# Edge-count blocks in bf16 and node rows split into three bf16 parts, in a two-layer graph kernel

### What is the reference?

```python
def layer0(x, src, dst, edge_attr):              # N = 12500 nodes, F = 96, E = 400000 edges, dst sorted
    msg = relu(x[src] + edge_attr @ We + be)      # edge_attr has 32 features
    h = x + segment_sum(msg, dst, N)
    h = relu(h @ W1 + b1) @ W2 + b2
    h = (h - mean(h, 0)) * rsqrt(var(h, 0) + 1e-5) * gamma + beta
    return relu(h)

def layer1(x, src, dst):                          # two hops, self loops added to the edges
    deg = segment_sum(1, dst, N) + 1
    norm = rsqrt(deg[src]) * rsqrt(deg[dst])
    for _ in range(2):
        x = segment_sum(norm * x[src], dst, N)
    return x

x = layernorm(x + layer0(x, src, dst, edge_attr))
x = layernorm(x + layer1(x, src, dst))
```

### What does the change do?

Counts are stored as bf16, both in the staging tile and in DRAM. The node rows are split before each hop into a bf16 part, the bf16 part of the rest, and the bf16 part of what then remains; a block's product is one matmul of 288 columns for the three parts, which VectorE adds up afterwards. The blocks and part of the split rows lie in what was `xs`, the other parts in `wide`. Since bf16 holds whole numbers exactly to 256, each visit's product has one column more that sums the counts, ScalarE copies it, and if any sum is 256 or more the hops go over all edges by gathers. The words that steer the hops are therefore set after the first stage.

```diff
@@ -70,6 +70,14 @@
     SUBS = DENSE * P // SUBN
     SUBW = WINDOWS * SUBN
     HALF = SUBW // 2
+    KEYS = SUBW + 2
+    MOST = 256.0
+    PARTS = 3
+    XF = PARTS * F
+    EARLY = 16
+    CHUNK = 8
+    NCH = -(-WINDOWS // CHUNK)
+    ORDER = [*range(EARLY // CHUNK, NCH), *range(EARLY // CHUNK)]
     PER = 3
     LOWS = 1
     TV = PER * RING
@@ -81,7 +89,7 @@
     DIV = 1024
     assert LOWS < PER and SUBW < 512 and WINDOWS % 2 == 0 and SUBS + TV <= DIV and TV % HOTS == 0 and VISITS - SUBS < PAIRS
 
-    a_dram = nc.dram_tensor("counts_scratch", (P, 2, SUBS + TV, HALF), F32, kind="Internal").ap()
+    a_dram = nc.dram_tensor("counts_scratch", (P, 2, SUBS + TV, HALF), BF16, kind="Internal").ap()
     cnt_dram = nc.dram_tensor("pairs_scratch", (CG * P,), F32, kind="Internal").ap()
     x1_dram = nc.dram_tensor("x1_scratch", (WINDOWS * P, F), F32, kind="Internal").ap()
     xb_dram = nc.dram_tensor("xb_scratch", (WINDOWS * P, F), F32, kind="Internal").ap()
...
@@ -152,17 +160,16 @@
         src_c, dst_c = (wide[:, i * C2:(i + 1) * C2] for i in range(2))
         src_ci, dst_ci = src_c.bitcast(I32), dst_c.bitcast(I32)
         at = 2 * C2
-        stage_a = wide[:, at:at + HOTS * SUBW].rearrange("p (s h c) -> p s h c", s=HOTS, h=2)
-        at += HOTS * SUBW
-        key_hot = wide[:, at:at + HOTS * SUBW].bitcast(BF16)
-        at += HOTS * SUBW
+        stage_a = wide[:, at:at + HOTS * HALF].bitcast(BF16).rearrange("p (s h c) -> p s h c", s=HOTS, h=2)
+        at += HOTS * HALF
+        key_hot = wide[:, at:at + HOTS * KEYS].bitcast(BF16)
+        at += HOTS * KEYS
         low_hot = wide[:, at:at + HOTS * P].bitcast(BF16)
         at += HOTS * P
         key_no = wide[:, at:at + SUBW // 2].bitcast(F16)
-        assert at + SUBW // 2 <= 4 * RING * SUPER and HOTS * SUBW % 2 == 0
-
-        blocks = [wide[:, h * (P // SUBN) * HALF:(h + 1) * (P // SUBN) * HALF].rearrange("p (n v) -> p n v", v=WINDOWS // 2) for h in range(2)]
-        assert 2 * (P // SUBN) * HALF <= 4 * RING * SUPER
+        at += SUBW // 2
+        most_hot = wide[:, at:at + -(-VISITS // 2)].bitcast(BF16)[:, 0:VISITS]
+        assert at + -(-VISITS // 2) <= 4 * RING * SUPER
         src_all = sb("src_all", [P, SUPERS * G], U32)
         dst_all = sb("dst_all", [P, SUPERS * G])
         span_f = sb("span_f", [ROWS, RING, 2])
@@ -170,6 +177,29 @@
         span_w = sb("span_w", [ROWS, RING, 2], I32)
         span = sb("span", [1, TURNS * SPAN], I32)
         xs = sb("xs", [P, WINDOWS * F])
+        xs16 = xs[:, :].bitcast(BF16)
+        BLOCK = P * WINDOWS // 2
+        blocks = [xs16[:, h * BLOCK:(h + 1) * BLOCK].rearrange("p (n v) -> p n v", v=WINDOWS // 2) for h in range(2)]
+        parts_early = xs16[:, 2 * BLOCK:2 * BLOCK + EARLY * XF]
+        parts_late = wide[:, :].bitcast(BF16)[:, 0:(WINDOWS - EARLY) * XF]
+        assert 2 * BLOCK + EARLY * XF <= 2 * WINDOWS * F and (WINDOWS - EARLY) * XF <= 8 * RING * SUPER and EARLY % CHUNK == 0
+        dense_sum = sb("dense_sum", [P, F])
+        most_seen = sb("most_seen", [P, 2])
+
+        def parts_of(v, n=1):
+
+            tile, at = (parts_early, v) if v < EARLY else (parts_late, v - EARLY)
+            return tile[:, at * XF:(at + n) * XF]
+
+        def part_of(n, k):
+
+            v = ORDER[n] * CHUNK
+            return parts_of(v, min(CHUNK, WINDOWS - v)).rearrange("p (w k f) -> p w k f", k=PARTS, f=F)[:, :, k, :]
+
+        def windows_in(n):
+
+            v = ORDER[n] * CHUNK
+            return v, min(CHUNK, WINDOWS - v)
         agg = sb("agg", [P, WINDOWS * FD])
         dis = sb("dis", [P, WINDOWS])
         inv = sb("inv", [P, WINDOWS])
...
@@ -630,8 +677,8 @@
                 pe.wait_ge(pair_hot, v + 1)
                 for c in range(2):
                     at = slot * 2 + c
-                    mm = nc.tensor.matmul(count_ps[:, bass.ds(to, SUBW)], low_hot[:, at * P:(at + 1) * P],
-                                          key_hot[:, at * SUBW:(at + 1) * SUBW], start=False, stop=(c == 1), skip_group_check=True)
+                    mm = nc.tensor.matmul(count_ps[:, bass.ds(to, SUBW + 1)], low_hot[:, at * P:(at + 1) * P],
+                                          key_hot[:, at * KEYS:at * KEYS + SUBW + 1], start=False, stop=(c == 1), skip_group_check=True)
                 mm.then_inc(visit_done, 1)
 
             pe_windows = [[pe.alloc_register(f"pe_{n}{s}") for n in ("first", "last")] for s in range(RING)]
@@ -660,6 +707,8 @@
                 turn(t, False)
             turn(TURNS - 1, True)
 
+            pe.wait_ge(s_most, 2)
+            nc.tensor.matmul(bank[0][:, 0:1], ones[:, :], most_seen[:, 1:2], start=True, stop=True).then_inc(s_bad, 1)
 
             def turn_h(j, nw):
                 pe.wait_ge(m_h, j + 1)
@@ -722,8 +771,7 @@
                             pe.wait_ge(dense_acc, w + dense_n * h + 1)
                         if i == 0:
                             pe.wait_ge(block_in[half], (w + dense_n * h) * 16 + 16)
-                        mm = nc.tensor.matmul(bank[5][:, 0:F], blocks[half][:, :, i],
-                                              xs3[:, v, :], start=(v == 0), stop=(v == WINDOWS - 1))
+                        mm = nc.tensor.matmul(bank[5][:, 0:XF], blocks[half][:, :, i], parts_of(v), start=(v == 0), stop=(v == WINDOWS - 1))
                         if i == WINDOWS // 2 - 1:
                             mm.then_inc(block_used[half], 1)
                     if hi == WINDOWS:
...
@@ -809,7 +857,8 @@
                 act.wait_ge(visit_done, v + (HOTS + 1))
                 at = turn_of(act, act_from, par * 512, 512)
                 nc.scalar.copy(stage_a[:, slot, :, :].rearrange("p h (d v) -> p h d v", d=SUBN),
-                               count_ps[:, bass.ds(at, SUBW)].rearrange("p (d h v) -> p h d v", d=SUBN, h=2)).then_inc(visit_copied, 1)
+                               count_ps[:, bass.ds(at, SUBW)].rearrange("p (d h v) -> p h d v", d=SUBN, h=2))
+                nc.scalar.copy(most_hot[:, bass.ds(v, 1)], count_ps[:, bass.ds(at + SUBW, 1)]).then_inc(visit_copied, 1)
 
             def turn(t, last):
 
@@ -898,6 +947,22 @@
             scale(GROUPS - 1, 0, LAST)
             ln_root(NORMS)
 
+            act.wait_ge(ln, (NORMS + 1) * CH + 1)
+            for h in range(2):
+                for n in range(NCH + 2):
+                    if n < NCH:
+                        v, nw = windows_in(n)
+                        if h == 0 and v < EARLY:
+                            act.wait_ge(s_x1, 16 * (NORMS + 1))
+                        if h == 1:
+                            act.wait_ge(s_scaled, v // NORM + 1)
+                        nc.scalar.copy(part_of(n, 0), agg3[:, v:v + nw, 0:F]).then_inc(part_hi, 1)
+                    if 1 <= n < NCH + 1:
+                        act.wait_ge(rest_one, NCH * h + n)
+                        nc.scalar.copy(part_of(n - 1, 1), rest_of(n - 1)).then_inc(part_mid, 1)
+                    if n >= 2:
+                        act.wait_ge(rest_two, NCH * h + n - 1)
+                        nc.scalar.copy(part_of(n - 2, 2), rest_of(n - 2)).then_inc(part_low, 1)
 
             def store_out(i, w, nw, rows_of=P):
                 hold(act, s_res, i + 1)
...
@@ -1121,13 +1188,15 @@
 
             nc.vector.tensor_tensor(ctl_f[:, 3:4], ctl_f[:, 7:8], turns_f, ALU.min).then_inc(s_ctlf, 1)
             nc.vector.tensor_tensor(ctl_f[:, 4:5], ctl_f[:, 8:9], dense_n_f, ALU.min).then_inc(s_ctlf, 1)
-            dve.wait_ge(s_ctlf, 10)
-            nc.vector.tensor_copy(ctl[:, :], ctl_f[:, 0:5]).then_inc(s_ctl, 1)
+            nc.vector.memset(ctl_f[:, 10:15], 0.0).then_inc(s_ctlf, 1)
+            dve.wait_ge(s_ctlf, 11)
+            nc.vector.memset(ctl_f[:, 11:12], float(TURNS)).then_inc(s_ctlf, 1)
+            dve.wait_ge(s_ctlf, 12)
+            nc.vector.tensor_tensor(ctl_f[:, 0:5], ctl_f[:, 0:5], ctl_f[:, 10:15], ALU.subtract).then_inc(s_ctlf, 1)
             dve.wait_ge(s_spand, 64)
             dve.wait_ge(s_zero, 5)
             dve.wait_ge(s_vis, VIS)
             dve.wait_ge(idx_taken, 2 * RING * G + 1)
-            first_turn, hop_turns, dense_n, dense_1, dense_2 = control(dve)
             dve_turn = dve.alloc_register("dve_turn")
             dve_win = dve.alloc_register("dve_win")
             dve_after = dve.alloc_register("dve_after")
...
@@ -1248,6 +1318,19 @@
             turn(TURNS - 1, True)
             dve.wait_ge(acc_done, SUPERS + 2)
 
+            dve.wait_ge(visit_copied, VISITS + 1)
+            nc.vector.tensor_reduce(most_seen[:, 0:1], most_hot, AX_X, ALU.max).then_inc(s_most, 1)
+            dve.wait_ge(s_most, 1)
+            nc.vector.tensor_scalar(most_seen[:, 1:2], most_seen[:, 0:1], MOST, None, ALU.is_ge).then_inc(s_most, 1)
+            dve.wait_ge(s_bad, 1)
+            nc.vector.tensor_scalar(ctl_f[:, 9:10], bank[0][0:1, 0:1], 0.0, None, ALU.is_equal).then_inc(s_ctlf, 1)
+            dve.wait_ge(s_ctlf, 14)
```

(64 more changed lines are left out.)

### What does the profiler show before the change?

One profiled execution on the slowest core, in us unless ns is written; L12 is line 12 of the kernel. 1 busy time (PEld: TensorE's weight loads), 2 busy tenths in 40 slices (PEclk: granted clock), 3 DMA queues, 4 the chain that ended last, 5 costly groups with the idle time before them and its releaser, 6 DMA issues. The chain is left out here.

```text
span 8938.0 us, 181807 instructions
## 1 busy us (share of the span) xinstructions
PE 7452.5 (83%) x36037; PEld 6160.8 (69%) x36038; DVE 3917.5 (44%) x11728; ACT 2265.8 (25%) x5781; POOL 5804.6 (65%) x5896
## 2 busy tenths in 40 slices
PE   4777777777777777777749999999998999999995
PEld 2444444444444445444529999999998999999995
DVE  6666666666666666666671122222221122222224
ACT  2555555455544544444430000000000000000000
POOL 3777777677777767776704477677774477666772
PEclk7888888788888878888875556566665575555665
DMA  3233333333333433444423334333434343343433
GB/s 85 63 74 80 87 89 91 91 97 99 100 99 100 104 102 103 104 105 104 106 75 139 139 122 136 121 130 129 134 124 137 129 144 129 122 136 123 138 123 86
DMA packets 649684, 982.65 MB, mean 110 GB/s; under 512 B 200713, under 2 KB 538652, under 8 KB 632781
## 3 DMA queue, kind: packets, MB, share of 16 engines
q1 hardware_dynamic: 448180, 682.09, 22.2%
q0 software_dynamic: 188000, 289.14, 15.1%
q10 hardware_dynamic: 12722, 4.80, 0.2%
HBM read 751.67 MB, written 223.87 MB: 109 GB/s over the span
## 5 line engine op out<-in xcount | busy, mean ns | idle before, releaser
L513 POOL DMA_INDIRECT rows<-xb_scratch,idx x3125 | 3095.8, 991 | 1264.2 <-issue 900.0
L513 POOL DMA_INDIRECT rows<-g_scratch,idx x2750 | 2697.0, 981 | 1621.8 <-issue 974.1
L725 PE MATMUL count_ps<-xs,wide 128*128 128x96 f32 x12152 | 2774.0, 414 | 138.9 <-DVE agg L1350 85.3
L725 PEld LDWEIGHTS count_ps<-xs,wide 128*128 128x128 f32 x12152 | 2718.3, 314 | 152.8 <-issue 98.6
L1168 DVE SCALAR_TENSOR_TENSOR hot<-dst_all,base,node 128x640 f32<-128x640 f32 x1405 | 1222.4, 883 | 1444.3 <-issue 1440.4
L1185 DVE TENSOR_TENSOR agg<-agg,bank 128x97 f32 (+3 forms) x1175 | 321.3, 273 | 3022.9 <-PE bank L561 2926.2
L633 PE MATMUL count_ps<-wide 128*128 128x392 bf16 x3750 | 1113.5, 385 | 399.7 <-DVE wide L1157 371.0
L561 PE MATMUL bank<-rows,hot 128*128 128x96 f32 x6820 | 1441.2, 395 | 0.4 <-DMA rows<-g_scratch,idx 0.4
L1157 DVE TENSOR_SCALAR wide<-wide,sub_base 128x392 bf16<-128x392 f16 x3750 | 1378.5, 389 | 22.1 <-PE count_ps L633 13.8
L561 PEld LDWEIGHTS bank<-rows,hot 128*128 128x128 f32 x6820 | 1380.7, 306 | 1.3 <-issue 0.8
L811 ACT COPY wide<-count_ps 128x392 f32 x1875 | 903.2, 482 | 1788.2 <-PE count_ps L633 1651.6
(11 more groups left out here) (174 smaller groups left out, 3047.8 us busy)
## 6 DMA issues: line engine op xcount, KB each, us to landing
wide<-counts_scratch SPq DMA_DIRECT2D x124, 3136.0 KB
counts_scratch<-wide SPq DMA_DIRECT2D x992, 196.0 KB
ea_sb<-in_edge_attr_dram SPq DMA_DIRECT2D x625, 80.0 KB
rows<-xb_scratch,idx POOLq DMA_INDIRECT x3125
rows<-g_scratch,idx POOLq DMA_INDIRECT x2750
counts_scratch<-wide SPq DMA_DIRECT2D x883, 0.8 KB
g_scratch<-agg SPq DMA_DIRECT2D x24, 384.0 KB, 3.0
xb_scratch<-agg SPq DMA_DIRECT2D x1, 4704.0 KB, 19.8
```

The source lines that it names most:

```text
L513: pool.indirect_dma_start(rows[:, s, g * F:(g + 1) * F], None, table, bass.IndirectOffsetOnAxis(ap=idx[:, s * G + g:s * G + g + 1], axis=0 ...
L725: mm = nc.tensor.matmul(bank[5][:, 0:F], blocks[half][:, :, i], xs3[:, v, :], start=(v == 0), stop=(v == WINDOWS - 1))
```

### What were the times without the change?

| | us |
|---|---|
| median of 3 runs | 8933.7 |
| lowest and highest | 8908.7, 8937.17 |
| the profiled execution, span | 8938.0 |
| PE busy / its weight loads busy | 7452.5 / 6160.8 |
| VectorE busy | 3917.5 |
| ScalarE busy | 2265.8 |
| GpSimd busy | 5804.6 |

### Did it help?

New time over old: 0.9481, so faster.

The kernel after takes 8456.4 us (median of 4 runs, 8453.59 to 8461.97) beside 8921.2 us for the kernel before (4 runs, 8901.37 to 8937.17): a ratio of 0.9481, 95% interval 0.9442 to 0.952. It is faster, by about 465 us. The profiled execution took 8459.9 us.

What follows compares the result with a forecast made beforehand. PE was taken to bound the hops before, GpSimd's gathers after. Sum: 8934 - 420 (hops) + 30 (node split) + 10 (block reductions) + 30 (one-column copy) - 30 (halved loads) = about 8550 us, range 8410 to 8680.

Steps and rivals of the forecast that it cites:

- PE is the limit of the hops; the gathers take over at 1.31 us each: In the two hops PE stops being the limit; GpSimd's 2750 gathers, one every 1.31 us, then take 3600 us.
- A block product takes 0.21 to 0.29 us, PE's work falls to some 2900 us: In the hops, 6076 block products fall from 2774 to about 1500 us, PE's work from some 4100 to 2900 us.
- The seven turns of each hop that carry a whole block stay with PE (30 us); the break between the hops costs 50 us; last products: Added to the hops' 3600 us of gathers: whole-block turns about 30 us, turnover about 50 us, last products; some 3710 us.
- The split of the node rows costs 15 us net per hop: Splitting nodes on ScalarE and VectorE takes about 35 us per hop, mostly under the first 25 gathers; 15 us net each.
- Halved block loads give back 30 us: At the starts of the hops, halved block loads save perhaps 30 us.
- The one-column copy costs at most 30 us: First stage: ScalarE's extra copy per visit, about 0.2 us, 1875 times, adds some 30 us at most, gathers nearly bounding it.
- The strongest way to the other side: the copy costs 375 us in full, the bf16 products save only 300 us: Copy stays wholly in PE's chain, low clock limits the bf16 saving: ends near 9010 us; slower was given 0.04.

### Why the kernel became faster by 465 us, and where the forecast was off

**The main cause.** In the two hops (the last 19 slices of the page before) PE was the limit, 4006 us busy of 4127 us, and the change took 1743 us of its work away; then the issue of gathers on GpSimd set the hops, 2750 gathers in 3614 us, and only 505 us were gained. Both halves were shown. With a fifth of the gathers left out of the hops, the kernel before did not gain (8923.3 beside 8911.6 us) and the kernel after fell by 695 us, to 7761.8 us (one run each). With a third of the columns in each block product, the kernel after did not gain (8483.7 against 8456.4 us).

**The time and its range.** 8550 us were predicted, with a range of 8410 to 8680 us; 8456.4 us were measured. The way and the mechanism were right, the size was 94 us short, all of it in the hops: from the first gather to PE's last product they took 4146 us before and 3619 us after, 527 us less, where 420 us had been counted.

**"PE is the limit of the hops; the gathers take over at 1.31 us each."** Right: measured, (3614.2 - 30.7) / 2749 = 1.304 us, with the one break between the hops taken off. But 1.31 us was called the undisturbed pace, and it is not. The 28.86 us from which it was taken hold a wait for a slot, that is, for a free buffer of rows (0.80 us of idle time) and two lengthened gathers (1.37 and 1.18 us); undisturbed, a gather comes every 1.25 us (0.94 us and 0.30 us to the next), and 2750 of them would be some 3440 us. The number held because VectorE's one-hots lengthen gathers in the kernel after as well, to 0.999 us in the mean, so it is right in part by luck.

**"A block product takes 0.21 to 0.29 us, PE's work falls to some 2900 us."** The step was too high: 0.192 us and 2263 us. The block products fell to 1164.5 us instead of some 1500 us. The estimate came from the products of 392 columns that count the edges in the first stage, which run two at a time; the block products run ten or twenty in a row. No run shows how much of the difference that is. And the products of gathered rows, which nothing was taken off for, fell from 1441.2 to 1226.3 us, since the granted clock in the hops rose from 0.60 to 0.73. Both of its levels can be read in the timeline of the kernel after (start, length), 20 block products at 2.4 GHz in the first turns, and 10 at 1.2 GHz:

```profile
4766.31 2.61 PE L774 MATMUL count_ps<-wide,xs 128*128 128x288 bf16 x20
6503.18 2.43 PE L774 MATMUL count_ps<-wide,xs 128*128 128x288 bf16 x10
```

This did not matter for the time, since PE was no longer the limit.

**"The seven turns of each hop that carry a whole block stay with PE (30 us); the break between the hops costs 50 us; last products."** These terms were the most off: with them the hops were put at 3710 us, where 3619 us were measured from the first gather to PE's last product; some 30 us of the 3710 were for last products. In the first whole-block turns PE was busy 27.6 of 40 us and GpSimd 30.6, as in the rest of the hops:

```profile
4800.00:4840.00 40.00, 27.62 (x191) 24.53 (x190) 9.21 (x24) 0.00 (x0) 30.55 (x32) 0.85 0.43 123
5040.00:5080.00 40.00, 27.31 (x155) 23.91 (x153) 10.11 (x23) 0.00 (x0) 30.86 (x31) 0.73 0.27 78
```

So they cost nothing extra (30 us less than counted). The break shrank too, because PE no longer ran behind. Before, GpSimd's last gather of the first hop started at 6723.97 us and the next hop's first at 6774.91; after, 6518.51 and 6550.15. In GpSimd's timeline (start, length, idle before it), before and then after:

```profile
6774.91 4.89 POOL L513 DMA_INDIRECT rows<-g_scratch,idx  x1 [49.99 <-issue]
```

```profile
6550.15 1.66 POOL L559 DMA_INDIRECT rows<-g_scratch,idx  x1 [30.69 <-issue]
```

PE's last products of the first hop, before and then after:

```profile
6744.45 2.43 PE L561 MATMUL bank<-rows,hot 128*128 128x96 f32 x10
```

```profile
6521.23 2.42 PE L607 MATMUL bank<-rows,hot 128*128 128x96 f32 x10 [4.79 <-DMA rows<-g_scratch,idx]
```

They end 22.9 us behind the start of the last gather before, and 5.1 us after, which is 17.8 of the 19.3 us by which the break shrank. The same shows at the end: PE's last product ends 5 us behind the start of the last gather instead of 27 us, so the term for last products was some 25 us too high, and the stretch from there to the end took 112.7 instead of 135.6 us.

**"The split of the node rows costs 15 us net per hop."** It cost less. The first products start 28 us after the first gather (4761.1 and 4733.0 us), but GpSimd has 25 gathers to issue into its five slots, had issued about 20 of them by then, and never waited over 0.3 us for a slot afterwards. What is left is that VectorE's part of the split lengthens gathers: in the first 30 us 20 of them took 24.17 us, 1.21 us each instead of 0.94, some 5 us a hop; the copy of the node rows that it replaces held up one gather in each hop by some 4 us.

**"Halved block loads give back 30 us."** That term was not there: with every half block loaded twice the kernel after took 8455.3 us, as with one load. Before, PE waited 107.9 us in all for four loads at the starts of the hops, but such a wait is no longer on the path.

**"The one-column copy costs at most 30 us."** Undersized by about half. The copy is made once for each of the 1875 visits, the steps in which the first stage counts edges on PE. Without it the kernel took 8387.5 us, 50 to 69 us less (by the ratio to the kernel before and by the bare times), and the first stage's last gather started 53 us earlier; with two copies it took 8512.3 us. 1875 copies of 0.168 us are 315 us of ScalarE. The copy sits between such a visit's product and the signal that frees its buffer, and PE, which does its work in order, was already waiting there (351.3 us before, 477.0 us after); the first stage was near its limit by gathers, but not at it. Between the profiles before and after the first stage is longer by 36 us only. What made up for the rest was not tried: the stores of half the size are one candidate, scatter of this stage between executions (4512.7 to 4539.1 us with the same code) another.

**"The strongest way to the other side: the copy costs 375 us in full, the bf16 products save only 300 us."** Neither came: the copy cost 50 to 69 us, and the block products took 1609.5 us less.

**Not in the forecast:** the words that set how many turns and blocks the hops have are now made after the first stage. The reduction of the copied sums and what hangs on it take VectorE from 4555.3 to 4562.9 us in the profile after, the larger part of the 13.8 us in the stretch between the first stage and the hops.

### What carries over to other kernels?

When one engine has 97% of a stretch and another waits 650 us for it, the second one's own pace is the least that the stretch can fall to: 2750 gathers at the 1.31 us read in the kernel before are 3600 us, and the hops after took 3614 us, while PE's own saving was more than three times what came out. A tiny operation is priced by where it signals: 0.17 us per visit, 315 us of work, cost some 60 us in all, since it sat ahead of the release of a buffer in a chain across four engines. And terms for start-up waits should be asked whose wait it is: what only the old limit waited for is no gain once the limit has moved.

### What did the runs show of the hardware?

**The granted clock of TensorE in the hops was lower where PE waited more for gathers.** It was 0.80 with a fifth of the gathers left out (PE 68% busy), 0.73 in the kernel after (63%), and 0.57 with a third of the columns (53%). The waits for gathers there were 733.7, 1149.2 and 1442.3 us, 2.6, 3.0 and 3.7 us each. The same products of gathered rows took 1092.9, 1226.3 and 1483.8 us, so a third of the columns made the rest of PE's work slower. The direction agrees with the Trainium skill, "TensorE: Matmul & The Clock Gate", section "HAM oscillation — how this bites in real kernels", where bursts of matmuls shorter than the waits for their data fall back to the low level each time. No run here changed the waits without the work or the gathers, so that they are the cause is not shown. The kernel before does not fit: PE was 97% busy in its hops with f32 products, and its clock was 0.60. Why is open.

**VectorE holds up the issue of a gather that begins while it works on certain instructions.** Undisturbed the issue takes 0.94 us. Before, at the start of the second hop, VectorE copied all node rows until 6778.98 us, and the gather that began beside it took 4.89 us, until 0.82 us after the copy was over:

```profile
6773.92 5.06 DVE L1345 COPY xs<-agg 128x9408 f32<-128x9408 f32 x1 [11.12 <-issue]
```

In the kernel after, the one-hots do it on a small scale. A gather that begins behind a one-hot's start ends 0.82 us after that one-hot (6019.31 and 6018.49 us); one that begins just ahead of it takes its 0.94 us:

```profile
6017.61 0.88 DVE L1237 SCALAR_TENSOR_TENSOR hot<-dst_all,base,node 128x640 f32<-128x640 f32 x1 [5.22 <-issue]
6017.73 1.58 POOL L559 DMA_INDIRECT rows<-g_scratch,idx  x1 [0.30 <-issue]
...
6024.23 0.94 POOL L559 DMA_INDIRECT rows<-g_scratch,idx  x1 [0.30 <-issue]
6024.33 0.88 DVE L1237 SCALAR_TENSOR_TENSOR hot<-dst_all,base,node 128x640 f32<-128x640 f32 x1
```

In that trace 470 of the hops' 2750 gathers begin during a one-hot and take 1.244 us in the mean; the 2083 that begin with VectorE idle take 0.943 us, and none of them more than 0.962 us.

The Trainium skill, "SBUF — State Buffer", section "Who interferes with whom", says that VectorE in its two-port copy modes shuts GpSimd out for the whole instruction, which the row of the copy agrees with. It also says that an operation with two SBUF inputs collides with GpSimd's reads, but infers that making the descriptors of a DMA does not suffer from it. The one-hots have two SBUF inputs, and here the issue of a DMA did suffer; the measurement decides. With the mean gather at 0.999 us against the median of 0.944 us, that is about 0.055 x 2750 = 150 us of the hops, an upper bound worked out from the means and not tried.
